# A product with each segment's end moved from the weighing stretches into the gathering stretches of a three-layer graph kernel

### What is the reference?

```python
for i in range(3):
    h = (x @ W[i]).reshape(n, 4, -1)
    e = leaky_relu((h * a_src[i]).sum(-1)[src] + (h * a_dst[i]).sum(-1)[dst], 0.2)
    alpha = exp(e - segment_max(e, dst)[dst]) / segment_sum(...)[dst]
    y = segment_sum(alpha[:, :, None] * h[src], dst).mean(axis=1) + bias[i]
    x = y + y @ skip_W[i] + skip_b[i]
    if i != 2: x = relu(x)
```

### What does the change do?

In layers 0 and 1 the gathering stretch multiplies the masked own rows with `minus_w` into a new PSUM bank (`p_own`), ScalarE copies the bank to SBUF (`own_part`) and it is stored to a new DRAM table, `own_parts`. In layer 0 this store stands in place of that of `nodes_t`; in layer 1 it is one more. The weighing stretch of both layers loads `own_parts` in place of `nodes_t`, TensorE leaves the product out, and VectorE adds the loaded block to the bank of the four heads into `joined`, which the scan then reads. Layer 2 stays as it was.

```diff
 
-def gather_sources(nc, s, layer, x_rows, slot_rows, nodes_t, goes_table, differences, x_first, x_first_t, x_next, out):
+def gather_sources(nc, s, layer, x_rows, slot_rows, nodes_t, own_parts, goes_table, differences, x_first, x_first_t, x_next, out):
 
...
         p_rows = [pb(f"p_rows{n}", [P, BLOCK]) for n in range(2)]
+        if not last:
+            p_own = pb("p_own", [P, BLOCK])
+            own_part = sb("own_part", [P, 2, BLOCK])
         if last:
...
                     else:
+                        if not last and begun(j - RING):
+                            sp.wait_ge(q.own_ready, j - RING + 1)
+                            hold(sp, q.passed)
                         sp.dma_start(ends_t[:, slot, :], block_rows(nodes_t, block_at(j))
...
                         mm.then_inc(q.src_turned, 1)
+                    if not last and live(j):
+                        if first:
+                            pe.wait_ge(q.masked, j + 1)
+                        else:
+                            landed(pe, nodes_loaded, j, slot, 1)
+                        if begun(j - 1):
+                            pe.wait_ge(q.own_kept, j)
+                        nc.tensor.matmul(p_own[:, :], s.minus_w[:, layer, :], ends_t[:, slot % 2 if first else slot, :],
+                                         start=True, stop=True).then_inc(q.own_ready, 1)
                     if live(j - layer - 1):
...
                                       ).then_inc(stored[place], 16)
-                        if first:
-                            act.dma_start(block_rows(nodes_t, block_at(n)), ends_t[:, place, :]
+                        if not last:
+                            act.wait_ge(q.own_kept, n + 1)
+                            act.dma_start(block_rows(own_parts, block_at(n)), own_part[:, place, :]
                                           ).then_inc(ends_stored[place], 16)
...
                                              ).then_inc(alone_act[k], 1)
+                    if not last and live(j):
+                        act.wait_ge(q.own_ready, j + 1)
+                        if begun(j - 2):
+                            act.wait_ge(ends_stored[slot % 2], 8 * (j - slot % 2))
+                        nc.scalar.copy(own_part[:, slot % 2, :], p_own[:, :]).then_inc(q.own_kept, 1)
                     if not last and live(j - layer - 1):
...
                     act.wait_ge(rows_stored[slot], 8 * NBLOCKS)
-                    if first:
+                    if not last:
                         act.wait_ge(ends_stored[slot], 8 * NBLOCKS)
...
                             if begun(j - 2):
-                                dve.wait_ge(ends_stored[two], 8 * (j - two))
+                                dve.wait_ge(q.own_ready, j - 1)
                                 dve.wait_ge(q.spread, j - 1)
...
         sums_t = sb("sums_t", [P, 2, BLOCK])
+        joined = None if last else sb("joined", [P, 2, BLOCK])
         new_t = sb("new_t", [P, 2, BLOCK])
...
                     if begun(j - RING):
-                        sp.wait_ge(q.headed, j - RING + 1)
+                        sp.wait_ge(q.headed if last else q.joined, j - RING + 1)
                         hold(sp, q.passed)
...
                     place = ring % 2
-                    landed(pe, nodes_loaded, n, ring, 1)
                     if begun(n - 2):
-                        pe.wait_ge(q.scanned, n - 1)
-                    nc.tensor.matmul(p_sum[place][:, :], s.minus_w[:, layer, :], ends_t[:, ring, :], start=True, stop=False)
+                        pe.wait_ge(q.scanned if last else q.joined, n - 1)
+                    if last:
+                        landed(pe, nodes_loaded, n, ring, 1)
+                        nc.tensor.matmul(p_sum[place][:, :], s.minus_w[:, layer, :], ends_t[:, ring, :], start=True,
+                                         stop=False)
                     for h in range(HEADS):
...
                         mm = nc.tensor.matmul(p_sum[place][:, :], s.gat_f[:, layer, h * D:(h + 1) * D],
-                                              scaled[:, place, h, :], start=False, stop=h == HEADS - 1)
+                                              scaled[:, place, h, :], start=h == 0 and not last, stop=h == HEADS - 1)
                     mm.then_inc(q.headed, 1)
...
                         dve.wait_ge(q.headed, n + 1)
+                        if not last:
+                            landed(dve, nodes_loaded, n, (ring - 1) % RING, 1)
+                            if begun(n - 2):
+                                dve.wait_ge(q.scanned, n - 1)
+                            v.tensor_tensor(joined[:, place, :], ends_t[:, (ring - 1) % RING, :], p_sum[place][:, :], ALU.add
+                                            ).then_inc(q.joined, 1)
+                            dve.wait_ge(q.joined, n + 1)
                         landed(dve, goes_loaded, n, (ring - 1) % RING, 1)
...
                             dve.wait_ge(q.biased, n - 1)
-                        v.tensor_tensor_scan(sums_t[:, place, :], goes[:, (ring - 1) % RING, 0:BLOCK], p_sum[place][:, :],
+                        v.tensor_tensor_scan(sums_t[:, place, :], goes[:, (ring - 1) % RING, 0:BLOCK],
+                                             p_sum[place][:, :] if last else joined[:, place, :],
                                              sums_t[:, 1 - place, BLOCK - 1:BLOCK] if begun(n - 1) else 0.0, ALU.mult,
...
     nodes_t = [dram(f"nodes_t{l}", (NBLOCKS * P, BLOCK)) for l in range(LAYERS)]
+    own_parts = dram("own_parts", (NBLOCKS * P, BLOCK))
     differences = dram("differences", (NBLOCKS * P, BLOCK))
```

More of the change, by code:

```diff
@@ L1647, in gather_sources @@
         back_steps = 1 + MOMENT_STEPS
-        with phase(nc, f"gather{layer}", "gidx_fed", "gathered_a", "gathered_b", "gathered_c", "gathered_d", "src_turned",
+        with phase(nc, f"gather{layer}", "own_ready", "own_kept", "gidx_fed", "gathered_a", "gathered_b", "gathered_c", "gathered_d", "src_turned",
                    "node_turned", "masked", "spread", "subtracted", "scored", "node_scored", "alone_mm0", "alone_mm1",
@@ L2118, in weigh_nodes @@
                    "diff_d", "nodes_a", "nodes_b", "nodes_c", "nodes_d", "goes_a", "goes_b", "goes_c", "goes_d", "firsts_a",
-                   "firsts_b", "firsts_c", "firsts_d", "widened", "scaled", "headed", "scanned", "biased", "masked",
+                   "firsts_b", "firsts_c", "firsts_d", "widened", "scaled", "headed", "joined", "scanned", "biased", "masked",
                    "turned", "copied", "sidx_fed", "stored_a", "stored_b", "ends_a", "ends_b", "step", "rstd_ready",
@@ L2423, in build @@
             after = min(layer + 1, LAYERS - 1)
-            gather_sources(nc, s, layer, x_rows[layer], slot_rows, nodes_t[layer], goes_table, differences, x_rows[0],
+            gather_sources(nc, s, layer, x_rows[layer], slot_rows, nodes_t[layer], own_parts, goes_table, differences, x_rows[0],
                            x_first_t, x_rows[after], out)
             attention_weights(nc, s, layer, pieces_table)
-            weigh_nodes(nc, s, layer, differences, nodes_t[layer], nodes_t[after], goes_table, pieces_table, slot_rows,
+            weigh_nodes(nc, s, layer, differences, own_parts if layer < LAYERS - 1 else nodes_t[layer], nodes_t[after], goes_table, pieces_table, slot_rows,
                         out if layer == LAYERS - 1 else x_rows[after])
```

### Where does the old version spend its time?

How to read it: one execution, slowest core, us unless ns; L and a number is a source line. 1 busy time by engine, 2 the same in 40 slices (tenths; PEclk the granted TensorE clock), 3 DMA queues, 4 the chain that set the end, 5 groups by cost and what they waited for, 6 DMA issues and landing times. The chain is left out here.

```text
span 7536.3 us, 105439 instructions
## 1 busy us (share of the span) xinstructions
PE 5185.5 (69%) x20221; PEld 2970.8 (39%) x20221; DVE 4240.0 (56%) x11933; ACT 1870.1 (25%) x4446; POOL 4586.1 (61%) x4338
## 2 busy tenths in 40 slices
PE   0256555555648888866664999677399977746997
PEld 0144344344435555544441444344144433322333
DVE  1244444444435555544447666344666659988998
ACT  0122222222223333322221222233122223321111
POOL 0377777777756666656651555777155567733555
PEclk9688888888889999988886999888699989978999
DMA  7444444444446666649982455688244559944554
GB/s 311 62 99 99 98 97 96 99 98 99 99 116 185 182 178 176 173 145 295 297 270 71 148 158 163 212 275 269 76 148 157 161 191 314 315 156 124 155 162 134
DMA packets 871029, 1256.16 MB, mean 167 GB/s; under 512 B 183834, under 2 KB 422874, under 8 KB 868595
## 3 DMA queue, kind: packets, MB, share of 16 engines
q1 hardware_dynamic: 561945, 772.63, 33.2%
q0 software_dynamic: 181984, 248.06, 14.7%
q10 hardware_dynamic: 127008, 234.48, 8.2%
HBM read 742.15 MB, written 560.34 MB: 173 GB/s over the span
## 5 line engine op out<-in xcount | busy, mean ns | idle before, releaser
L1714 POOL DMA_INDIRECT src_rows_g<-x_rows,gidx_g x1176 | 1214.6, 1033 | 450.4 <-issue 340.1
L2177 POOL DMA_INDIRECT x_rows<-rows_n,sidx_n x784 | 792.6, 1011 | 873.8 <-ACT node_scores L2252 545.6
L2208 PE MATMUL p_sum_n<-scaled_n,gat_f 128*128 128x512 f32 x2352 | 1077.2, 601 | 0.0
L757 POOL DMA_INDIRECT sums_out<-rev_rows,ridx x392 | 642.6, 1639 | 227.9 <-issue 148.2
L2291 DVE TENSOR_TENSOR scaled_n<-difference_n,p_wide_n 128x512 f32<-128x512 f32 x1176 | 726.5, 678 | 38.2 <-PE p_wide_n L2193 23.0
L2208 PEld LDWEIGHTS p_sum_n<-scaled_n,gat_f 128*128 128x128 f32 x2352 | 455.8, 194 | 579.7 <-issue 573.4
L2177 POOL DMA_INDIRECT out<-normal_n,sidx_n x392 | 385.7, 984 | 472.8 <-DVE normal_n L1173 376.4
L1408 POOL DMA_INDIRECT slot_rows<-new_rows,places x392 | 396.5, 1012 | 248.6 <-DVE places L1564 116.3
L2193 PE MATMUL p_wide_n<-pieces_n,sel 12*128 12x512 bf16 x1176 | 393.3, 386 | 223.5 <-DMA pieces_n<-pieces_table 132.8
L958 DVE TENSOR_TENSOR hidden<-hid,b_edge 128x256 f32<-128x256 f32 x392 | 166.5, 425 | 668.0 <-PE hid L850 668.0
L2242 ACT ACTIVATE new_t_n<-sums_t_n,bias_cols 128x512 f32<-128x512 f32 x294 | 212.2, 722 | 1215.3 <-DVE sums_t_n L2312 1215.3
(11 more groups left out here) (320 smaller groups left out, 10086.5 us busy)
## 6 DMA issues: line engine op xcount, KB each, us to landing
alone_in_g<-x_first_t SPq DMA_DIRECT2D x294, 256.0 KB
differences<-difference_g ACTq DMA_DIRECT2D x294, 256.0 KB
difference_n<-differences SPq DMA_DIRECT2D x294, 256.0 KB
ends_t_n<-nodes_t SPq DMA_DIRECT2D x294, 256.0 KB, 3.3
x_rows<-alone_rows_g ACTq DMA_DIRECT2D x196, 272.0 KB
hidden_before_t<-hid_cols SPq DMA_DIRECT2D x98, 512.0 KB, 3.6
hidden_before<-hidden_before_t SPq DMA_DIRECT2D x98, 512.0 KB, 3.6
nodes_t<-ends_next_n ACTq DMA_DIRECT2D x196, 256.0 KB
```

The lines of the kernel that those rows point to most:

```text
L757: pool.indirect_dma_start(sums_out[:, :], bass.IndirectOffsetOnAxis(ap=ridx[:, half, k:k + 1], axis=0), rev_rows[:, half, k, :], None, com ...
L1714: pool.indirect_dma_start(rows[:, slot, c, :], None, x_rows[:, :], bass.IndirectOffsetOnAxis(ap=gidx[:, slot, c:c + 1], axis=0)).then_inc( ...
L2177: pool.indirect_dma_start(table[:, :], bass.IndirectOffsetOnAxis(ap=sidx[:, slot, c:c + 1], axis=0), normal[:, slot, c, :] if last else ro ...
L2208: mm = nc.tensor.matmul(p_sum[place][:, :], s.gat_f[:, layer, h * D:(h + 1) * D], scaled[:, place, h, :], start=False, stop=h == HEADS - 1)
```

### What were the times without the change?

| what | value |
|---|---|
| median of 3 runs | 7551.44 us (7538.27 to 7554.63) |
| profiled execution, own time | 7537.98 us |
| its span | 7536.3 us |
| PE busy, of the span | 5185.5 us (69%) |
| DVE busy, of the span | 4240.0 us (56%) |
| POOL busy, of the span | 4586.1 us (61%) |
| ACT busy, of the span | 1870.1 us (25%) |

### Did it help?

New time over old: 1.0266, so slower.

| | median us | runs |
|---|---|---|
| before | 7553.03 | 4 |
| after | 7751.56 | 4 |

The ratio is 1.0266, 95% interval 1.0246 to 1.0286: the change costs 198.5 us. The profiled execution took 7745.33 us (before 7537.98). From the page of the kernel after: span, busy time by engine, and granted clock and DMA share in 40 slices.

What follows compares the result with a forecast made beforehand. The prediction took weighing to be bound by a two-block loop through scatter landing, VectorE, ScalarE and GpSimd, not TensorE. It summed 7551 + 70 (addition) + 10 (second gathering) to about 7631 us, predicting 7630 us, range 7565 to 7680.

Steps and rivals of the forecast that it cites:

- Weighing is not paced by TensorE: Weighing, layers 0 and 1: a loop through scatter landing, VectorE, ScalarE and GpSimd sets 6.83 us a block; removing the product counts nothing.
- The prediction's sum: Weighing loop: 6.95 us from scatters to index copy plus 6.72 us from copy to scatters, 13.67 us, taken as two blocks.
- The price of the addition: Weighing: VectorE's addition adds 0.72 us in each two blocks, 0.36 us a block, 70 us over 196 blocks.
- In the first gathering stretch one 256 KB store replaces another, and I expect nothing: Layer 0's gathering: the new store replaces one of equal size, so no time was added.
- the 10 us for the second: Second gathering stretch (layer 1): 98 more stores of 256 KB were counted as 10 us.
- The comparison with the third gathering stretch: Second gathering stretch: the added stores bring it near the third's 314 GB/s, which paces nearly alike; 10 us counted.
- The other side: Weighing: TensorE is the true limit, product's removal saves about 108 us, total 7453 us; faster by over 0.2% had chance 0.12.

### Why was the prediction right in direction and far too small?

**Main cause.** The kernel became slower by 198.5 us (ratio 1.0266) for two separate reasons of which the forecast held one. With the changed weighing alone it took 80 us more: the addition lies in the loop that paces that stretch. With the changed gathering alone it took 114 us more, mostly for the new store: where it is issued (up to 14 us in layer 0 and 47 in layer 1), and in layer 1 that it is there at all (41 us). Some 21 us of layer 0 have no shown cause. The prediction was 7630 us with a range of 7565 to 7680; measured were 7751.56 us.

**Weighing is not paced by TensorE: right.** The prediction said that a loop through the scatters' landing, VectorE's program and ScalarE's copies sets the pace, with TensorE off it although busy 96% of the time. With the product left out and nothing put in its place the kernel took 7528.85 us against 7529.56 us. With four buffers for the slot index, so that VectorE no longer waited for the scatters of two blocks back, the changed weighing (fed with own rows that no product had passed) fell by about 145 us a stretch. These two runs show the loop, and so does VectorE's wait for a landing in each of 57 blocks. The prediction's sum does not: it added 6.95 us from a scatter's start to an index copy and 6.72 us from the index copy before that to the scatters after, and found two blocks. In a steady stretch any two events that come once a block give twice the block's time when they are paired so, on the path or off it: the sum is only the 6.80 us between the two copies and the 6.87 us between the two scatters. The scatters at its second end are also the next ones, and not the next but one; the forecast does not hang on that. The page "Perfetto Trace Analysis" of the Trainium skill, section Identifying the Most-Contended Engine, says that matmul busy time is a poor measure of TensorE's headroom and asks for the share of peak FLOPs and the weight loads' busy share instead. The trace of before agrees: matmuls 385 of 400 us, weight loads 186 of 400 us, and leaving out the product, 65.9 us of matmul in 57 blocks, bought nothing.

**The price of the addition: right, a little low.** The prediction took 0.72 us in a loop of two blocks, 0.36 us a block, 70 us in all. With the changed weighing alone 80.3 us were measured, 0.41 us a block. The addition itself took 678 ns, as forecast, and from the index copy's start to the scan's start, averaged over blocks 20 to 74 of layer 0, it was 3.82 us with it and 3.11 us without product and addition: 0.71 us in the loop of two blocks, where 0.72 were forecast. The scatter calls on GpSimd, also in the loop, took 1061 ns on average with the changed weighing alone and 1028 ns without product and addition; four of them in two blocks make 0.07 us a block, which fits the rest, but no run isolated it.

**"In the first gathering stretch one 256 KB store replaces another, and I expect nothing": the failed step, with the 10 us for the second.** Measured were 36 and 90 us (27 and 86 us in a second trace, of the changed gathering alone). The sum counted bytes and looked at GpSimd's and the DMA engines' room, and did not follow when the new store is issued and who waits for it. Three parts follow.

*Where the store is issued.* ScalarE issues the store of a block's own part two steps after the copy, a few microseconds before it wants that very buffer again, and in layer 1 waited for it in 63 of 63 blocks, 3.2 us each; from issue to the next copy it took 5.6 us in the block shown. Where the store was issued in the step of its copy, that wait was gone and the gathering stretches fell by 14 and 47 us (5 and 43 us against the second trace). The store of before in layer 0 was issued as late, but there VectorE waited for it, and not ScalarE, which issues the stores and frees the banks. The kernel before, 3500 to 3900 us:

```profile
DVE ends_t_g L1852 <- DMA nodes_t<-ends_t_g: 91.3, 33, 3.9
```

The Trainium skill's page "DMA: Bandwidth & Descriptors", section Anatomy of one DMA — SWDGE (gpsimd) path, puts the fixed share of a transfer issued by GpSimd at about 2.0 us, most of it the receipt of the last byte. The scatters of the weighing stretch before agree: their issue ends at 4306.53 and the copy that they release starts at 4308.64, 2.1 us later. The store that ScalarE issues in gathering took longer to land, a median of 5.0 us in layer 1 with the DMA engines busy 0.84 of the time.

*That it is there at all.* The additional store of layer 1 cost 41 us, not 10, even when issued early: with this store left out the stretch fell from 728.6 to 687.8 us, against 685.7 us before, with product and copy still in it, so these two cost some 2 us there. The comparison with the third gathering stretch (314 GB/s) misled. That one stores two tables a block and this one now three, all issued by ScalarE. The first gathering stretch of the kernel before also stores three and took 732.9 us, near the 728.6 us of layer 1 with the early store; that neighbour would have given about 47 us, but which property of the three makes them dear was not tried apart. With the early store VectorE waited 3.9 us on average for the store of differences (227.5 us, 59 times), where in the kernel before, 4850 to 5250 us, it was 2.5 us:

```profile
DVE difference_g L1871 <- DMA differences<-difference_g: 181.9, 74, 5.0
```

*What stays open.* In layer 0 21 us are left, with as many stores as before. Moving product, copy and store a block later changed nothing (753.9 us against 754.8 us). TensorE's and ScalarE's added work in their fixed order is the candidate, though in layer 1 the same work cost 2 us; no run left it out in layer 0, and this stays open.

**The other side.** TensorE as the true limit would have given 7453 us. With only the product left out the time did not move (7528.85 us against 7529.56 us), so in the kernel as it was nothing of that could be had.

### What carries over to other kernels?

An engine at 96% may sit off the path: find the wait that ends on a landing in every block, and follow the work from it back to the issue of that DMA, to see that nothing on the way waits for the full engine. That the halves of such a loop add up to a whole number of blocks is no test, as those of any pair of events do; cutting the loop, here with two more buffers, or taking work out beside it, is one. Work added inside the loop cost about its duration over the number of blocks that the loop spans (0.41 us a block for 0.68 us over two), and work taken from outside it brought nothing. For a new store, ask in which step it is issued, who waits for its buffer and how long a landing takes under load, before counting its bytes; issue it right behind the instruction that fills it, and compare with a stretch that stores as many tables.

### What was not expected of the hardware?

- A 256 KB store issued by ScalarE took a median of 5.0 us to land, between 2.7 and 6.4 us, in layer 1's gathering after the change, with the DMA engines busy 0.84 of the time.
- With a smaller share of its time busy TensorE had less granted clock (0.90 after, 0.98 before), between its levels of 1.2 and 2.4 GHz on average, and its busy time fell by only 28 us in 400 although the product had been 66 us of them and fewer blocks passed (54 scans, not 58). With the product left out and nothing else it was 0.94, at 363 of 400 us, and the stretch took as long as before within 3 us. Its clock was 1.00, at 391 of 400 us, once the loop was cut.
- Scatter calls of GpSimd took 1017 ns on average before, 1067 ns after, and 1144 ns with the loop cut, with VectorE busy 249, 274 and 347 us of 400. The shortest stayed at 980 ns and the median at 983 or 984 ns, so the mean grew by some long calls (the longest took 1504 ns before, 1959 after and 1961 with the loop cut). Whether VectorE's work is the cause was not tried.
